# Choices, gates and outputs taken 128 tokens at a time, with another order of VectorE's work, in a fused attention and product-key expert kernel

## The chip, the cores and the metric

The kernel runs as one program on the 8 cores of one Trainium2 chip, each core on 1,024 of the 8,192 tokens (2 batches of 512 positions). The metric is the device time of the slowest core in microseconds (us). The engines are TensorE (PE in the rows; PEld is its weight load), VectorE (DVE), ScalarE (ACT), GpSimd (POOL) and SyncE (SP), whose queue issues the transfers.

## The reference

```python
x = x + local_attention(layernorm(x), Wq, bq, Wk, bk, Wv, bv)      # window of 5 positions
# feed-forward: product-key experts, on u = layernorm(x), 256 columns
xn  = (u - mean) * rsqrt(var + eps) * gamma + beta                 # statistics over all tokens
q   = (xn @ w_q.T)                                                 # 2 sides, 8 heads, 128 wide
sim = einsum('pbnhd,hkpd->pbnhk', q, keys_p)                       # 64 keys of each side
scores, idx = top_k(sim, 8)                                        # per side and head
all_scores  = scores[0][..., :, None] + scores[1][..., None, :]    # 64 pairs
sc, pk      = top_k(all_scores, 8)
indices     = take_along_axis(all_idx, pk, -1)                     # idx0 * 64 + idx1
hmid = sigmoid(sc) * gelu(einsum('bnd,bnhkd->bnhk', u, down[indices]))
x = x + einsum('bnhk,bnhkd->bnd', hmid, up[indices])
```

The kernel does not gather rows. It multiplies every token with all 4,096 rows of `down` that can be named, applies gelu, multiplies the result with a grid of gates (a token's eight gates per head at the places of its indices, zero elsewhere) and multiplies that with all of `up`.

## The kernel before

Attention and the layer norms run first, in 34 steps of 124 positions (every core needs the statistics of all tokens). At its end SP loads pieces of tables, and the expert stage begins. Its units of work are:

- **hidden(d)**, L806 to L818 (rows of L817): 12 matmuls of 128x256 for one of 16 pieces of `down` and one group of 256 tokens; ScalarE's `gelu` (L971) writes the grid. Each operand is split in a high and a low part, hence three products. Low parts of `down` and `up` stand in scratch memory and are loaded piece by piece, 256 KB each, into rings of four (L483). There are 4 groups, so 64 units.
- **choices** of a tile of 128 tokens: `choice_scores` on TensorE (L769, 8 matmuls), then on VectorE `best_keys` (L1271), `name_keys` (L1277), `best_pairs` (L1292, L1294), `name_pairs` (L1301), `pair_places` (L1307), `pick_keys` (L1314, L1316) and `encode` (L1321 to L1328); TensorE turns the codes (`turn_codes`, L782), ScalarE copies them (L1038 to L1041), GpSimd splits the gates (L616). There are 8 tiles.
- **gates(q)**, rows of L830: 32 small matmuls for 16 tokens, from one-hots that VectorE builds (`one_hots` L1344: `rows_hot`, `cols_hot`; `first_parts` L1355: `cols_gate`). VectorE's `weigh` (L1375, `grid<-grid,both`) multiplies them into the grid. There are 64 units. The next gates wait for it, since there is one result buffer.
- **add_up**, rows of L799: 12 matmuls of 128x256 for one piece of `up`. ScalarE rounds the grid's slice (L994, `wgt_hi`), GpSimd subtracts for the low part (L608, `wgt_lo`; in the last group VectorE does, L1364). There are 64 units.

The order of each engine is written out: rounds r = -2 to 4 of 16 steps each. In round r the choices of group r+2, the gates of group r+1 and the outputs of group r are made, with hidden units in rounds -2 to 1. So add_up of a group begins when all 16 gates of it are done. On TensorE a step is (scores), hidden, gates, add_up; on VectorE it is weigh, one-hots, parts, and then a share of the choices. Ahead of round -2 TensorE makes most column sums (`most_sums`), hidden(0) to hidden(2), the last two sums (L743, which wait for VectorE's `last_added`), then hidden(3) to hidden(6). VectorE's normalization waits for these sums, ScalarE's `group_scaled(0)` (L959) for it and for gelu(5), the first scores for that. Splitting `up` (ScalarE L938, GpSimd L584, store L517) lies in round -2.

Of the kernel before, what the change touches and what calls it, by code (L numbers as in the profile page):

```python
# [19 lines left out]
def window_attention_peer_kernel(  # L20
# [26 lines left out]
    P = 128  # L47
# [31 lines left out]
    with ctx:  # L79
# [123 lines left out]
        wgt_hi = [t[:, :, :].rearrange("p k n -> p (k n)")[:, 0:CS * GT].rearrange("p (c t) -> p c t", c=CS) for t in wv_parts]  # L203
        wgt_lo = [sb(f"wgt_lo{i}", [P, CS, GT], f32r) for i in range(2)]

        a_hi, a_lo = [t[:, :, :].rearrange("p c t -> p (c t)").rearrange("p (c n) -> p c n", c=HC) for t in wgt_lo]
# [4 lines left out]
        stage = stage.rearrange("p (n e) -> p n e", n=ST)  # L211

# [41 lines left out]
        up_in = [sem(f"up_in{i}") for i in range(4)]  # L254
        out_done = [sem(f"out_done{i}") for i in range(2)]
# [76 lines left out]
        hits_ready = sem("hits_ready")  # L332
        first_ready = sem("first_ready")
# [45 lines left out]
        def hidden_at(r, s_):  # L379

            if r == -2:
                left = ST - AHEAD
                return [AHEAD + k for k in range(left) if (ST * (k + 1) - 1) // left == s_]
            d = ST * (r + 2) + s_ - 1
            return [d] if ST <= d < ST * GROUPS else []
# [9 lines left out]
        CODES_AT = (TS + 2, 2)  # L395
        INPUT_AT = TS + 4
        SPLIT_AT = (TS + 5, 5)
        TANH_AT = 7
        SPREAD_AT = 6
# [3 lines left out]
        def _(sp):  # L403
# [76 lines left out]
            def load_lo(ring, landed, scratch, used, n):  # L480

                wait(sp, used, n - 3)
                sp.dma_start(ring[n % 4][:, :].bitcast(f32), scratch[n % ST, :, :]).then_inc(landed[n % 4], 16)  # L483

            def load_residual(g, at, stored):

                wait(sp, out_done[at], stored)
                sp.dma_start(xres[at][:, :, :], x2_t[GT * g:GT * (g + 1), :].rearrange("(u p) d -> p u d", p=P)
                             ).then_inc(xres_in[at], 16)

            def experts(half, par):
                r = 2 * half + par
                for s_ in range(ST):
                    if s_ == 0 and is_group(r - 1):
                        wait(sp, y_added, r)
                        sp.dma_start(out_t[GT * (r - 1):GT * r, :].rearrange("(u p) d -> p u d", p=P),
                                     xres[1 - par][:, :, :]).then_inc(out_done[1 - par], 16)
                    for d in hidden_at(r, s_):
                        if d + 3 < ST * GROUPS:
                            load_lo(down_lo, down_in, down_lo_d, hid_done, d + 3)  # L500
                    if r == -2:
                        store_up(s_)
                    if r == -1 and s_ == 0:
                        for i in range(4):
                            sp.wait_ge(up_out[i], 16 * ST // 4)
                    n = ST * r + s_ + 3
                    if 0 <= n < ST * GROUPS:
                        load_lo(up_lo, up_in, up_lo_d, y_done, n)
                    if s_ == 2 and r >= -1 and is_group(r + 3):
                        load_choices(r + 3)  # L510
                    if s_ == 8 and is_group(r + 1):
                        load_residual(r + 1, 1 - par, 16 * (half + par))

            def store_up(n):

                sp.wait_ge(table_split, ST + n + 1)
                sp.dma_start(up_lo_d[n, :, :], up_lo[n % 4][:, :].bitcast(f32)).then_inc(up_out[n % 4], 16)  # L517
            for i in range(4):
                sp.wait_ge(down_out[i], 16 * ST // 4)
            for n in range(AHEAD + 3):  # L520
                load_lo(down_lo, down_in, down_lo_d, hid_done, n)
            rounds(-2, GROUPS, experts)
            for par in range(2):
                sp.wait_ge(out_done[par], 16 * GROUPS // 2)
# [3 lines left out]
        def _(pool):  # L528
# [58 lines left out]
            def experts(half, par):  # L587
                r = 2 * half + par
                for s_ in range(ST):
                    if is_group(r + 1) and s_ == SPLIT_AT[1]:  # L590
                        split_gates(2 * (r + 1) + 1, 1)
                    if is_group(r + 2) and s_ == SPLIT_AT[0]:
                        split_gates(2 * (r + 2), 0)
                    if is_group(r) and r != GROUPS - 1:
                        split_weights(ST * r + s_, s_)
                    if r == -2:
                        pool.wait_ge(table_rounded, ST + s_ + 1)
                        if s_ >= 4:
                            pool.wait_ge(up_out[s_ % 4], 16 * (s_ // 4))
                        split_table(up_lo[s_ % 4], up_hi, s_)  # L600

            def split_weights(d, s_):

                wait(pool, wgt_rounded, d + 1)
                wait(pool, y_done, d - 1)
# [873 lines left out]
```

## Time and profile before

| | |
|---|---|
| median of 3 runs | 566.95 us (558.97 to 568.51) |
| profiled execution | 558.91 us, span of its slowest core (core 1) 557.1 us |
| spans of the other cores | 543.6 to 557.0 us |
| mean granted TensorE clock, cores 0 to 3 / 4 to 7 | 0.909 / 0.942 |
| busy TensorE / VectorE / ScalarE / GpSimd | 90% / 84% / 53% / 42% |
| bytes moved | 69.14 MB |

All rows below are of core 1. Busy shares of TensorE count pipelined matmuls to modelled ends, so the work is best read from the starts in the chain of waits.

### The profile page before, as it was taken

How to read it: one execution, taken by the hardware profiler on the slowest of the kernel's cores; microseconds unless marked ns; L12 is line 12 of the kernel's file. 1: busy time of each engine (PE TensorE's matmuls, PEld its weight loads, DVE VectorE, ACT ScalarE, POOL GpSimd, SP SyncE). 2: the span in 40 equal slices, each digit the busy share in tenths (PEclk: the TensorE clock that was granted, in tenths of full speed). 3: DMA queues.
4: the chain of work that ended last, by engine and by line, in shares of the span. 5: the costliest groups of instructions: out<-in, count | busy, mean ns of one | idle time of the engine just before them, and what ended most of it. 6: DMA issues, size and time to landing. Idle time of an engine off the chain costs nothing.

```text
span 557.1 us, 14725 instructions; the slowest of 8 cores (543.6 to 557.1 us)
## 1 busy us (share of the span) xinstructions
PE 502.5 (90%) x5240; PEld 454.2 (82%) x5240; DVE 470.0 (84%) x1978; ACT 295.0 (53%) x728; POOL 235.9 (42%) x200
## 2 busy tenths in 40 slices
PE   3899799999999999699676969999999999888897
PEld 3899698898999989587556767998989989777797
DVE  2689799999988999938899798996878979999733
ACT  2389789899888888336522133342433424422232
POOL 3206587787866776407520001332322324344400
PEclk9599999999999999699787786888888899989999
DMA  7023665646532420036562232434334444334362
GB/s 176 33 74 112 213 184 166 202 135 212 167 115 76 132 96 1 1 114 191 171 189 76 79 114 87 138 120 131 116 98 152 131 122 150 94 92 120 96 188 97
DMA packets 46681, 69.14 MB, mean 124 GB/s; under 512 B 5264, under 2 KB 21648, under 8 KB 46608
## 3 DMA queue, kind: packets, MB, share of 16 engines
q1 hardware_dynamic: 46064, 67.67, 39.8%
q8 instruction: 42, 0.69, 0.5%
q10 hardware_dynamic: 544, 0.52, 0.3%
q14 instruction: 31, 0.25, 0.1%
HBM read 56.64 MB, written 11.53 MB: 122 GB/s over the span
## 4 chain that ended last, share of the span: by engine, by line
PE 49%; DVE 37%; issue 5%; DMA 3%; SPq 2%; ACT 2%; POOL 1%; DVEq 1%; POOLq 0%; ACTq 0%
PE bank L799 16%; PE bank L817 13%; PE bank L769 4%; DVE rows_hot L1344 4%; PE both L830 4%; DVE flat L1129 3%; PE bank L706 3%; DVE grid L1375 3%; DVE bst L1144 3%; PE bank L691 2%; DVE flat L1173 2%; DVE topi L1277 2%; DVE flat L1193 2%; DVE ln_lo L1185 2%; PE bank L721 2%
## 5 line engine op out<-in xcount | busy, mean ns | idle before, releaser
L608 POOL TENSOR_TENSOR wgt_lo<-grid,wgt_hi 128x512 fp32r<-128x512 f32 x48 | 63.6, 1325 | 136.4 <-DVE cols_gate L1355 96.1
L971 ACT ACTIVATE grid<-bank 128x512 f32<-128x512 f32 x64 | 38.1, 598 | 95.1 <-PE bank L817 94.9
L817 PE MATMUL bank<-ln_hi,down_hi 128*128 128x256 f32 x256 | 83.9, 328 | 1.2 <-DMA down_lo<-down_lo_scratch 1.2
L799 PE MATMUL bank<-up_hi,wgt_hi 128*128 128x256 f32 x256 | 81.1, 317 | 2.7 <-POOL wgt_lo L608 1.8
L994 ACT ACTIVATE wgt_hi<-grid 128x512 fp32r<-128x512 f32 x64 | 40.4, 632 | 76.2 <-PE bank L799 75.5
L817 PE MATMUL bank<-ln_lo,down_hi 128*128 128x256 f32 x256 | 78.7, 307 | 0.0
L817 PE MATMUL bank<-ln_hi,down_lo 128*128 128x256 f32 x256 | 78.7, 307 | 0.0
L799 PE MATMUL bank<-up_lo,wgt_hi 128*128 128x256 f32 x256 | 74.3, 290 | 0.0
L799 PE MATMUL bank<-up_hi,wgt_lo 128*128 128x256 f32 x256 | 74.2, 290 | 0.0
L691 PE MATMUL bank<-ln_hi,wgt_lo 128*128 128x256 f32 x272 | 59.3, 302 | 4.4 <-DVE ln_lo L1185 2.9
L817 PEld LDWEIGHTS bank<-ln_hi,down_hi 128*128 128x128 f32 x256 | 56.3, 220 | 4.0 <-DMA down_lo<-down_lo_scratch 2.2
L817 PEld LDWEIGHTS bank<-ln_lo,down_hi 128*128 128x128 f32 x256 | 56.5, 221 | 1.4 <-issue 1.4
L578 POOL TENSOR_TENSOR room<-room,flat 128x512 f32<-128x512 f32 x31 | 39.7, 1281 | 41.1 <-DVE flat L1173 41.1
L799 PEld LDWEIGHTS bank<-up_hi,wgt_hi 128*128 128x128 f32 x256 | 51.0, 199 | 6.8 <-POOL wgt_lo L608 2.8
L817 PEld LDWEIGHTS bank<-ln_hi,down_lo 128*128 128x128 f32 x256 | 56.4, 220 | 0.0
L830 PEld LDWEIGHTS both<-cols_gate,rows_hot 64*128 64x128 f16 x2048 | 31.1, 94 | 30.8 <-issue 25.9
L706 PE MATMUL bank<-wgt_hi,ln_hi 128*128 128x258 f32 x272 | 54.4, 297 | 0.9 <-DVE flat L1233 0.9
L830 PE MATMUL both<-cols_gate,rows_hot 64*128 64x32 f16 x2048 | 36.8, 175 | 19.6 <-DVE grid L1375 19.2
L1375 DVE TENSOR_TENSOR grid<-grid,both 128x512 f32<-128x512 f32 x64 | 43.3, 677 | 13.1 <-PE both L830 9.6
L1344 DVE TENSOR_TENSOR rows_hot<-iota_rows,codesT 128x1024 f16<-128x1024 f16 x64 | 52.9, 827 | 0.0
L691 PEld LDWEIGHTS bank<-ln_hi,wgt_lo 128*128 128x128 f32 x272 | 44.9, 193 | 9.3 <-DVE ln_lo L1185 8.7
L799 PEld LDWEIGHTS bank<-up_lo,wgt_hi 128*128 128x128 f32 x256 | 51.4, 201 | 0.3 <-issue 0.3
(152 smaller groups left out, 1374.4 us busy)
## 6 DMA issues: line engine op xcount, KB each, us to landing
down_lo<-down_lo_scratch SPq DMA_DIRECT2D x64, 256.0 KB, 2.9
up_lo<-up_lo_scratch SPq DMA_DIRECT2D x64, 256.0 KB, 2.7
flat<-x_tiles SPq DMA_DIRECT2D x34, 256.0 KB, 3.5
grid<-down_t SPq DMA_DIRECT2D x16, 256.0 KB, 4.9
down_lo_scratch<-down_lo SPq DMA_DIRECT2D x16, 256.0 KB, 4.4
grid<-up_c SPq DMA_DIRECT2D x16, 256.0 KB, 4.8
up_lo_scratch<-up_lo SPq DMA_DIRECT2D x16, 256.0 KB, 2.6
flat<-w_query SPq DMA_DIRECT2D x4, 512.0 KB, 5.1
```

The lines of the kernel that those rows point to most:

```text
L578: g.tensor_tensor(acc_mid[:, 0, :], acc_mid[:, 0, :], l2, ALU.add).then_inc(stats_added, 1)
L608: g.tensor_tensor(wgt_lo[s_ % 2][:, :, :].rearrange(tokens, b=ST), grid[d // ST % 2][:, :, s_, :, :].rearrange("p b c t -> p c b t"), wgt_ ...
L691: last = mm(ps_g[:, m, :], w, x_, start=(t_ == 0), stop=(t_ == len(terms) - 1))
L706: last = mm(ps_v[b], x_, w, start=(t_ == 0), stop=(t_ == len(terms) - 1))
L769: last = mm(ps_sim[m][:, :], lnbT[:, c, n % 2 * P:(n % 2 + 1) * P], fold[:, c, m * 512:(m + 1) * 512], start=(c == 0), stop=(c == HC - 1))
L799: last = mm(ps_y[:, u, :], w, t_, start=(s_ == 0 and m == 0), stop=(s_ == ST - 1 and m == len(terms) - 1))
L817: last = mm(ps_hid[s_ % 2][:, c * GT:(c + 1) * GT], w, x_, start=(m == 0), stop=(m == len(terms) - 1))
L830: last = mm(ps_gate[:, t % 2, j, :], rows_hot[s_ % 2][side, j // 2, :, j % 2], cols_gate[s_ % 2][side, m, j // 2, :, j % 2], start=(m == 0 ...
L971: a(grid[d // ST % 2][:, :, d % ST, :, :].rearrange("p b c t -> p c b t"), ps_hid[d % 2][:, :].rearrange("p (c b t) -> p c b t", c=CS, b=S ...
L994: a(wgt_hi[s_ % 2][:, :, :].rearrange(tokens, b=ST), grid[r % 2][:, :, s_, :, :].rearrange("p b c t -> p c b t"), ACT.Copy).then_inc(wgt_r ...
L1344: last = v.tensor_tensor(hits[s_ % 2][:, :, :, :], iota[:, :, :].unsqueeze(1).broadcast_to(shape), codesT[u][:, a_, j:j + PS].rearrange("p ...
L1375: v.tensor_tensor(block_, block_, ps_gate[:, :, :, :].rearrange("p h j n -> p n j h"), ALU.mult).then_inc(gated, 1)
```

## The change

The turn is now a tile's eighth. Turns T = 8p + b run from -4 to 79; in turn T TensorE makes gates(T-8) and, after it, add_up(T-17), and a tile's choices begin four turns before turn 8p. An add_up unit takes 128 tokens and two pieces of `up` (still 12 matmuls), so each tile runs through all 16 pieces: the low parts of `up` are loaded 6 times in pairs, and for the last two tiles once more into the room of `down_hi`, 112 loads for 64. `finish` and the stores of the output are by tile. The first five splits of `up` stand ahead of the turns on ScalarE, GpSimd (after a wait for `last_added`) and SP. On VectorE a turn is weigh, the steps of the choices that read two SBUF operands, `cols_hot`, `rows_hot`, `cols_gate`, and then searches. Hidden units are placed by a table of turns.

```diff
+        def hidden_at(turn):
+            pieces = [(FIRST + (8 - FIRST) * k // (ST - AHEAD), AHEAD + k) for k in range(ST - AHEAD)]
+            pieces += [(SECOND + (2 * ST - 8 - SECOND) * k // ST, ST + k) for k in range(ST)]
+            pieces += [(ST * g - TS + 1 + k, ST * g + k) for g in range(2, GROUPS) for k in range(ST)]
+            return [d for at, d in pieces if at == turn]
+        def up_piece(k):
+            return (k + ST // 2) % ST
+        def up_tables(turn):
+            left = ST - UP_EARLY
+            return [UP_EARLY + k for k in range(left) if FIRST + k * (6 - FIRST) // left == turn]
+        FIRST, SECOND = -4, 10
+        SCORES_AT = 2
+        INPUT_AT = 4
+        SPREAD_AT, TANH_AT, PLACES_AT = 2, 3, 4
+        CODES_AT, SPLIT_AT = 6, 7
+        UP_EARLY = 5
+        LAST = TILES - 2
...
 # SP
             for i in range(4):
                 sp.wait_ge(down_out[i], 16 * ST // 4)
+            for n in range(UP_EARLY):
+                store_up(n)                      # waits table_split, ST + n + 1
             for n in range(AHEAD + 3):
-                load_lo(down_lo, down_in, down_lo_d, hid_done, n)
-            rounds(-2, GROUPS, experts)
+                load_down_lo(n)
+            turns(experts)
+            def load_up_lo(m):
+                wait(sp, y_done, m - 1)
+                for n in (2 * m, 2 * m + 1):
+                    sp.dma_start(up_lo[n % 4][:, :].bitcast(f32), up_lo_d[n % ST, :, :]).then_inc(up_in[n % 4], 16)
...
 # GpSimd
-            rounds(-2, GROUPS - 1, experts)
+            pool.wait_ge(last_added, 2)
+            for n in range(UP_EARLY):
+                split_up(n)
+            turns(experts)
...
 # TensorE
+            def experts(turn, p, b):
+                if is_tile(p + 1) and b == SCORES_AT:
+                    choice_scores(p + 1)
+                if b == 0 and is_tile(p - 3):
+                    add_up(TS * (p - 2) - 1)
+                if p % 2 == 0 and is_group(p // 2 + 1) and b == INPUT_AT:
+                    group_input(p // 2 + 1)
+                for d in hidden_at(turn):
+                    hidden(d)
+                if is_tile(p - 1):
+                    gates(TS * (p - 1) + b)
+                if is_tile(p) and b == CODES_AT:
+                    turn_codes(p)
+                if b > 0 and is_tile(p - 2):
+                    add_up(TS * (p - 2) + b - 1)
...
             for d in range(BEFORE_SUMS, AHEAD):
                 hidden(d)
-            rounds(-2, GROUPS, experts)
+            choice_scores(0)
+            turns(experts)
+            add_up(TS * TILES - 1)
...
 # ScalarE
+            for k in range(UP_EARLY):
+                round_table(up_hi, up_piece(k), up_staged)
             for d in range(AHEAD - 1):
                 gelu(d)
...
+            def experts(turn, p, b):
+                if p % 2 == 0 and is_group(p // 2 + 1) and b == INPUT_AT:
+                    group_high(p // 2 + 1)
+                    group_scaled(p // 2 + 1)
+                if is_tile(p) and b == PLACES_AT:
+                    copy_places(p)
+                if is_tile(p - 2):
+                    round_weights(TS * (p - 2) + b)
+                for d in hidden_at(turn):
+                    gelu(d)
+                if is_tile(p) and b == CODES_AT:
+                    copy_codes(p, p % 2)
+                for k in up_tables(turn):
+                    round_table(up_hi, up_piece(k), up_staged)
...
 # VectorE
+            def experts(turn, p, b):
+                if b == 1 and is_tile(p - 3):
+                    finish(p - 3)
+                q = TS * (p - 1) + b - 1
+                if 0 <= q < ST * GROUPS:
+                    weigh(q)
+                n, k = (turn - FIRST) // TS, (turn - FIRST) % TS
+                if is_tile(n) and k == 6:
+                    add_pairs(n)
+                if is_tile(n - 1) and k < 3:
+                    (pair_places, pick_keys, encode)[k](n - 1)
+                if 0 <= q + 2 < ST * GROUPS:
+                    one_hots(q + 2, (q + 2) // TS, (q + 2) % TS)
+                    first_parts(q + 2, (q + 2) // TS, (q + 2) % TS)
+                if is_tile(p - 2) and p - 2 >= LAST:
+                    split_last(TS * (p - 2) + b)
+                if p % 2 == 0 and is_group(p // 2 + 1) and b == INPUT_AT:
+                    group_low(p // 2 + 1)
+                if is_tile(n):
+                    choices[k](n)
+            choices = (lambda n: best_keys(n, 0, range(NH)),
+                       lambda n: name_keys(n, 0, range(2)),
+                       lambda n: None,
+                       lambda n: name_keys(n, 0, range(2, NH)),
+                       lambda n: best_keys(n, 1, range(NH)),
+                       lambda n: name_keys(n, 1, range(NH)),
+                       best_pairs, lambda n: name_pairs(n, range(NH)))
```

Two places of the order follow. The first is SP's queue at the end of attention: L483 (L508 in the changed kernel) loads low parts of `down`, L517 (L560) stores those of `up`. Before:

```order
L425 DMA flat<-x_tiles 128x512 x2
L483 DMA down_lo<-down_lo_scratch 128x512 x10
L517 DMA up_lo_scratch<-up_lo 128x512
L483 DMA down_lo<-down_lo_scratch 128x512
L517 DMA up_lo_scratch<-up_lo 128x512 x2
```

Changed:

```order
L450 DMA flat<-x_tiles 128x512 x2
L560 DMA up_lo_scratch<-up_lo 128x512 x5
L508 DMA down_lo<-down_lo_scratch 128x512 x11
L560 DMA up_lo_scratch<-up_lo 128x512 x2
L508 DMA down_lo<-down_lo_scratch 128x512
```

Five stores of `up` now stand ahead of every load of `down`'s low parts. The second place is VectorE's queue where a tile's keys are picked and its codes made, beside the one-hots of an earlier tile. Before:

```order
L1375 TENSOR_TENSOR grid<-grid,both 128x512
L1344 TENSOR_TENSOR rows_hot<-iota_rows,codesT 128x1024
L1344 TENSOR_TENSOR cols_hot<-iota_cols,codesT 128x256
L1355 TENSOR_TENSOR cols_gate<-cols_hot,gate_parts 128x512
L1314 TENSOR_TENSOR room<-places,iota_keys 128x1024
L1316 TENSOR_TENSOR room<-room 128x1024
L1375 TENSOR_TENSOR grid<-grid,both 128x512
```

Changed:

```order
L1290 TENSOR_TENSOR ln_lo<-bank,ln_hi 128x512
L1316 MAX top<-bank 128x8 x8
L1425 TENSOR_TENSOR grid<-grid,both 128x512
L1364 TENSOR_TENSOR room<-places,iota_keys 128x1024
L1366 TENSOR_TENSOR room<-room 128x1024
L1396 TENSOR_TENSOR cols_hot<-iota_cols,codesT 128x256
L1396 TENSOR_TENSOR rows_hot<-iota_rows,codesT 128x1024
L1407 TENSOR_TENSOR cols_gate<-cols_hot,gate_parts 128x512
L1323 MAX_INDEX topi<-top,bank 128x8 x2
L1425 TENSOR_TENSOR grid<-grid,both 128x512
```

Picking keys now stands between weigh and the one-hots, the column one-hots are ahead of the row one-hots, and the low part of the next group's input (L1290, L1245 before) is ahead of the next tile's searches.

## Rows read from the trace of the kernel before

**Rows 1.** Busy time by stage: us, then PE, PEld, DVE, ACT, POOL; last TensorE's granted clock, DMA share, GB/s.

```profile
233.70:282.50 48.80, 42.50 (x240) 34.55 (x240) 35.94 (x193) 23.58 (x48) 22.24 (x17) 0.87 0.49 156
282.50:349.30 66.80, 54.01 (x807) 45.22 (x807) 59.81 (x246) 17.75 (x41) 2.19 (x3) 0.75 0.33 101
349.30:482.40 133.10, 132.88 (x1762) 120.77 (x1762) 115.81 (x458) 48.63 (x101) 44.04 (x36) 0.87 0.41 126
482.40:524.50 42.10, 33.80 (x685) 30.02 (x684) 40.34 (x66) 10.95 (x22) 18.98 (x17) 0.96 0.34 102
524.50:554.50 30.00, 28.34 (x216) 26.48 (x216) 12.98 (x19) 10.11 (x16) 1.20 (x1) 1.00 0.49 141
```

**Rows 2.** Chain that ended last, from 225 us: start, us, what.

```profile
228.98 1.23 POOL room L580
...
233.82 6.49 PE bank L817 x36
...
248.01 3.71 PE bank L769 x8
```

**Rows 3.** SP's queue in order of time, and landing times of the loads of `down_lo`.

```profile
200.02 46.74 SPq L483 DMA_DIRECT2D down_lo<-down_lo_scratch  x7
...
DMA to landing us min/median/max: 2.5/2.9/4.8
```

**Rows 4.** VectorE's last addition of sums (it signals `last_added`), and GpSimd's splits of `up`.

```profile
237.33 0.42 DVE L1111 TENSOR_TENSOR flat<-flat 128x256 f32<-128x256 f32 x1
...
254.37 9.38 POOL L584 TENSOR_TENSOR up_lo<-grid,up_hi 128x512 fp32r<-128x512 f32 x7 [4.00 <-ACT up_hi L938]
```

**Rows 5.** VectorE in order of time: ends of the first tile's choices.

```profile
261.09 1.34 DVE L1308 TENSOR_SCALAR pos<-besti 128x64 uint32<-128x64 uint32 x1
...
268.85 0.28 DVE L1328 SCALAR_TENSOR_TENSOR codes<-upper,part 128x128 f32<-128x128 f32 x1
```

**Rows 6.** TensorE in order of time, round -2, with the idle time before a row.

```profile
269.19 0.90 PE L782 MATMUL bank<-ident,codes 128*128 128x128 f32 x3 [3.68 <-DVE codes L1328]
...
272.36 0.41 PE L817 MATMUL bank<-ln_lo,down_hi 128*128 128x256 f32 x1
272.57 0.41 PE L817 MATMUL bank<-ln_hi,down_lo 128*128 128x256 f32 x1
```

**Rows 7.** Chain of waits, round -1: searches, and a step with scores.

```profile
294.91 1.69 DVE topi L1277 x9
...
303.46 1.11 DVE best L1294 x8
...
309.32 4.72 PE bank L769 x8
314.04 1.60 PE bank L817 x12
```

**Rows 8.** Chain of waits, rounds 0 and 1: a step of TensorE at either level of clock.

```profile
379.45 1.60 PE bank L817 x12
...
383.37 1.60 PE bank L817 x12
...
450.77 1.43 PE bank L817 x12
...
454.31 1.43 PE bank L817 x12
```

**Rows 9.** VectorE in order of time: a step of round 0, from weigh to the first search.

```profile
359.05 0.67 DVE L1375 TENSOR_TENSOR grid<-grid,both 128x512 f32<-128x512 f32 x1
...
360.90 0.49 DVE L1271 MAX8 top<-bank 128x8 f32<-128x64 f32 x3
```

**Rows 10.** Round 2: GpSimd's split, and VectorE's row one-hots beside it.

```profile
501.86 1.27 POOL L608 TENSOR_TENSOR wgt_lo<-grid,wgt_hi 128x512 fp32r<-128x512 f32 x1 [1.39 <-DVE cols_gate L1355]
...
502.21 1.48 DVE L1344 TENSOR_TENSOR rows_hot<-iota_rows,codesT 128x1024 f16<-128x1024 f16 x1
```

**Rows 11.** Windows as in the first group: the densest transfers.

```profile
280.00:285.00 5.00, 4.80 (x49) 2.84 (x47) 4.76 (x12) 0.46 (x2) 2.18 (x2) 0.81 0.84 268
```

More of the change, by code:

```diff
@@ L254, in window_attention_peer_kernel @@
         up_in = [sem(f"up_in{i}") for i in range(4)]
+        last_in = [sem(f"last_in{i}") for i in range(4)]
         out_done = [sem(f"out_done{i}") for i in range(2)]
@@ L377, in stored, with is_tile, turns @@
             return len([m for m in range(OWN) if m <= n and m % 2 == n % 2])
[L379 to L385, printed above, removed]
+        def hidden_at(turn):
[3 more added lines that the diff above has]
+            return [d for at, d in pieces if at == turn]
+        def is_tile(t):
+            return 0 <= t < TILES
+        def turns(body):
+            for turn in range(FIRST, TS * (TILES + 2)):
+                body(turn, turn // TS, turn % TS)
+        def up_piece(k):
[3 more added lines that the diff above has]
+            return [UP_EARLY + k for k in range(left) if FIRST + k * (6 - FIRST) // left == turn]
         def rounds(first, last, body):
@@ L478, in _ @@
             rounds(-2, STEPS + 3, attention)
[L480 to L512, printed above, removed]
@@ new lines, in store_tile @@
+            def store_tile(t):
+                wait(sp, y_added, t + 1)
+                sp.dma_start(out_t[P * t:P * (t + 1), :], xres[t // 2 % 2][:, t % 2, :]).then_inc(out_done[t // 2 % 2], 16)
+            def experts(turn, p, b):
+                for d in hidden_at(turn):
+                    if d + 3 < ST * GROUPS:
+                        load_down_lo(d + 3)
+                for n in up_tables(turn):
+                    store_up(n)
+                if turn == 2 * TS - 2:
+                    for i in range(4):
+                        sp.wait_ge(up_out[i], 16 * ST // 4)
+                    load_up_lo(0)
+                m = TS * (p - 2) + b + 1
+                if 0 < m < TS * LAST:
+                    load_up_lo(m)
+                if p == TILES - 1 and b > 0:
+                    for n in range((b - 1) * ST // 7, b * ST // 7):
+                        load_last(n)
+                if p % 2 == 0 and b == 4 and 2 <= p // 2 + 2 < GROUPS + 0 and p >= 0:
+                    load_choices(p // 2 + 2)
+                if p % 2 == 1 and b == 0 and is_group(p // 2):
+                    load_residual(p // 2)
+                if b == 2 and is_tile(p - 3):
+                    store_tile(p - 3)
@@ L1376, in weigh @@
                                 ALU.mult).then_inc(gated, 1)
-            def experts(half, par):
-                r = 2 * half + par
-                for s_ in range(ST):
-                    u = s_ // TS
-                    if s_ == 1 and is_group(r - 1):
-                        finish(r - 1, half if par else half - 1, 1 - par)
-                    g, b = (r + 1, s_ + 1) if s_ < ST - 1 else (r + 2, 0)
-                    q = ST * (r + 1) + s_ - 1
-                    if 0 <= q < ST * GROUPS:
-                        weigh(q)
-                    if is_group(g):
-                        one_hots(ST * g + b, 2 * g + b // TS, b)
-                        first_parts(ST * g + b, 2 * g + b // TS, b)
-                    if r == GROUPS - 1:
-                        split_last(ST * r + s_, s_, r % 2)
-                    if is_group(r + 3) and s_ == INPUT_AT:
-                        group_low(r + 3)
-                    n = 2 * (r + 2) + u - (1 if s_ % TS < 2 else 0)
-                    if (s_ >= 2 and is_group(r + 2)) or (s_ < 2 and is_group(r + 1)):
-                        choices[(s_ - 2) % TS](n)
```

257 lines of the change are left out of this document (113 added, 144 removed).

## The prediction

> **What bounds the kernel now.** I first read the busy time by stage [rows 1]. From the first hidden product at 233.7 us to the end, TensorE is busy 291.5 of 320.8 us; it is idle 6.3, 12.8, 0.2, 8.3 and 1.7 us in the five stages. So the whole expert stage is bound by TensorE, apart from round -1 (282.5 to 349.3, gates without outputs) and round 2 (482.4 to 524.5, gates and outputs without hidden products), where VectorE is busy 90% and 96%. The 29.3 us of idle TensorE are all that any other order can win: the change takes no matmul away. Next, the chain from 225 us on [rows 2]: the sums of GpSimd free TensorE, hidden products start at 233.8, the normalized input is there at 248.0 and the first scores start. Nothing in that chain waits for a transfer, because SP issued the loads of `down`'s low parts at 200 us [rows 3].
>
> **The start.** SP's five stores of `up` now stand ahead of those loads, and each waits for a split on GpSimd, which waits for `last_added`. That signal comes at 237.75 [rows 4]. Five splits at 1.24 (the GpSimd additions of the same size start 1.23 to 1.34 apart [rows 2, 4]) end at 244.1; a store's issue and a load's landing of 2.9 [rows 3] put the first low part at 247.2. TensorE's queue has hidden(0) ahead of the last sums, so the sums, the norm, the scores and everything behind move with it: **+13.5 us**. Bounds: +12.7 with splits at 1.23 and the shortest landing of 2.5, less a us if SP issues faster, so +11.5; +16 with splits at 1.34 and a landing of 4.8. Nothing covers it: what VectorE and ScalarE have next waits for the sums or for hidden products.
>
> **Start to first gates**, 48.8 us before (233.7 to 282.5). Scores begin 14.3 us after the start [rows 2], so at 261.5. VectorE made the first tile's choices in 19 us, 250.1 to 269.1, of which 4.6 was waiting for GpSimd's splits: `pos` (L1308) took 1.34 [rows 5], and 0.2 where GpSimd was idle. Five early splits remove about half of that. VectorE is at `pair_places` near 273. There it meets the new order: in turn 4 `group_low(1)` stands ahead of the second tile's searches, and it needs ScalarE's `group_high(1)`, TensorE's transposes of turn 4 and, ahead of these, the scores of the second tile (turn 2) and hidden(11) and (12), whose loads stand behind stores of `up` in SP's queue. I come to 284 for it, so VectorE idles about 11 us. `copy_places` is behind it on ScalarE, then keys and codes: codes at 291, gates(0) at 295 (codes to gates 3.9, transposes 0.9, copies 1.2, one-hots and parts 1.3). The interval is 48 us, **-1**: the second tile's choices are no longer in it, but that gain is spent on the wait. Bounds -6 (the wait is half as long) to +2 (matmuls at half the clock: after 3.68 us idle they started 0.21 apart, as in [rows 6], against 0.12).
>
> **First gates to first output product**, 66.8 before: 17 steps. Now 9 to 10 turns. A turn of VectorE is 1.85 for weigh, one-hots and parts [rows 9], and a tile's choices are 24 searches for greatest at 0.14 and 24 for places at 0.20 (1.11 and 1.69 for eight [rows 7]) and 5 of SBUF steps, 13 in all. Turns 7 to 16 hold 10 one-hots (1.25), 8 weighs (0.6) and 15.4 of choices, 33 us, and one turn with scores. That costs 5 more: scores 4.72 and two hidden products at 1.60 lie between two gates [rows 7], and VectorE has nothing else to do. With 1 us for the first output product, 39 us, **-28**, so outputs begin at 334 (349.3 before).
>
> **First output to last hidden product**, 133.1 before, bound by TensorE. From there to turn 56 there are 38 full steps, one more gate, two more outputs, five scores, five turned codes, two inputs. A full step is 3.92 at the granted clock of 0.81 and 3.54 at 1.0 [rows 8]; scores 4.2 and 3.4. At 0.81 that is 149 + 4 + 21 + 3 + 1 for a turn without a hidden product = 178. As before I let the clock rise at 442: 108 us at 0.81, the other 70 times 0.905: 171.6 us, **+38.5**. VectorE needs 30 in eight turns and TensorE 32.4 even at the full clock, so it stays TensorE's.
>
> **Tail**, 71.4 before (482.4 to 553.8). Turns 57 to 71 hold 15 gates and VectorE's 27.9 for them, 9 of the last tile's choices, eight splits of its own at 0.6, two finishes at 0.4, and 2 us of blocking and waiting for codes: 44.5. Then ten outputs at 1.57, 15.7. Together 60.2, **-11.2**. Two gains are in it: GpSimd's split of 1.27 no longer meets the row one-hots (1.48 instead of 0.69 [rows 10]), since it runs under searches and weigh, and ten output products are left at the end instead of 18.
>
> The finish and the last store handle half the bytes, -0.5. **Sum**: 13.5 - 1 - 28 + 38.5 - 11 - 0.5 = +11.7 us. Against the profiled execution's 558.9 that is **571 us**. This execution is 8 us below the shown median; runs near 567 and near 559 both occur, so 579 would be the same sum on the other.
>
> Of edits with little in them: column one-hots first hides a wait of 0.03 to 0.05 between them and the parts, in 64 turns 2 us, half where VectorE bounds. More loads: 112 against 64 of `up`, 12.6 MB. In full turns three loads of 256 KB in 3.55 us are 221 GB/s, below the 268 that one stretch shows [rows 11]; an output's load is issued when the unit two before it ends, 5.5 us ahead, and lands in 2.9 to 4.8. They hide.
>
> **Rivals.**
> *A, the start is paid back* (slower or faster by under 2%, about what a measurement of this kernel can tell from no change). If the wait in turn 4 is 5 us and not 11, and TensorE idles less in the gate stages than I count, the sum falls to between -5 and +7: 554 to 566. For it: VectorE's balanced turns; against: TensorE idles only 29.3 us in all, and I already leave it 30.
> *B, faster.* VectorE's order removes nearly all idle time in both gate stages: 29.3 - 5 = 24 won, 13.5 lost, -11: 548. It decides from 25 us of idle time removed, which would need gates of the first tile by 282; VectorE's 19 us of first choices [rows 5] and the delayed scores forbid that.
> *C, transfers bind.* In turns 57 to 63 two loads for outputs and 2.3 of the last table in 3.6 us ask for 313 GB/s, over the 268 shown [rows 11]; and output loads have one turn of lead instead of three. With 0.3 us lost on each of 48 units, 14, and 4 in those turns: 589. Against it speaks that a load of 256 KB lands in 4.8 at worst [rows 3], 0.7 before it is due; I give it 0.10. The Trainium skill (DMA: Bandwidth & Descriptors, Measured) gives about 358 GB/s for a core whose neighbour streams too; an estimate from that page would hide turns 57 to 63 and leave C only the lead.
> *D, no delay at the start*: if the loads were in flight earlier than the order of SP's queue says, all falls by 13.5 to 557. Only the wait on the split stands for it, and it is plain in the order; this is within A's range and its chance.
>
> **Chances.** Forecast 0.63 (564 to 580), A with D 0.23, B 0.04, C 0.10. The limit of 2% is 11.2 us, so the forecast lies across it: 0.42 of its 0.63 above. Slower by over 2%: 0.42 + 0.10 = 0.52. Within: 0.21 + 0.23 = 0.44. Faster: 0.04. The range 558 to 586 leaves out B, the lower part of A and the upper part of C; it takes in the bounds of the start (-3.5 to +2.5), of the first choices (-5 to +3), the tail (±3) and an execution at the upper level.
>
> **What would show it.** In the changed trace: the first row of hidden products near 247 released by a transfer, not 234; scores near 261.5; VectorE idle some 10 us ahead of L1290 near 284; gates from 295; outputs from 334 (VectorE-bound until then, scores on the chain once); full steps of 3.92 or 3.54 until about 506; row one-hots at 0.69 throughout; last output product near 566. Wrong if hidden products start by 236, if outputs start before 325, or if output products wait for `up_lo`.

## The result and the profile after

The changed kernel takes **578.73 us** in the median of 10 runs (571.39 to 595.2), the kernel before, beside it, 563.53 us (10 runs, 558.34 to 575.86). The ratio is **1.025**, 95% interval 1.016 to 1.035: slower, though the interval leaves open whether by over 2%. The profiled execution took 576.99 us, its slowest core, core 0, 575.1 us of that; all that follows is of core 0 unless another is named. (In some executions one die, cores 0 to 3 or 4 to 7, runs longer at a lower clock: medians are over all executions, ratios leave these out, and experiments 1 and 7 had too few others for a ratio.)

Busy time by stage of the changed kernel, columns as in [rows 1]: first hidden product to first gates, to the first output product, to the last hidden product, to the end of the outputs. The last row is the third stage again, on core 4.

```profile
247.40:296.70 49.30, 37.23 (x231) 32.17 (x231) 22.63 (x120) 19.50 (x41) 15.22 (x12) 0.87 0.48 157
296.70:336.20 39.50, 30.84 (x452) 25.46 (x452) 31.72 (x152) 9.18 (x21) 2.51 (x3) 0.69 0.32 100
336.20:508.80 172.60, 169.55 (x2218) 151.39 (x2215) 136.93 (x569) 61.38 (x128) 52.48 (x45) 0.88 0.60 181
508.80:572.20 63.40, 49.29 (x805) 45.10 (x804) 47.95 (x127) 17.34 (x33) 9.25 (x8) 0.95 0.48 139
...
337.10:503.50 166.40, 159.46 (x2225) 142.22 (x2216) 137.50 (x573) 61.41 (x128) 53.13 (x45) 1.00 0.70 189
```

The start is 13.7 us late, the stage of gates without outputs is 27.3 us shorter, the full stage 39.5 longer (172.6 against 133.1), the tail 8 shorter. TensorE is idle 12.1, 8.7, 3.1 and 14.1 us, 37.9 in all, where 29.3 stood before.

The chain that ended last (start, us, what):

```profile
243.58 3.68 DMA down_lo<-down_lo_scratch
247.40 5.92 PE bank L870 x36
...
261.02 3.70 PE bank L816 x8
...
285.98 0.70 DVE ln_lo L1290
...
336.24 1.82 PE bank L852 x12
338.05 4.20 PE bank L816 x8
342.25 1.60 PE bank L870 x12
343.85 0.50 PE both L883 x32
344.36 1.82 PE bank L852 x12
...
367.07 4.04 DMA up_lo<-up_lo_scratch
...
453.29 1.43 PE bank L870 x12
454.72 0.50 PE both L883 x32
455.22 1.63 PE bank L852 x12
```

Where [rows 2] had GpSimd's sums ahead of the hidden products, a load of `down`'s low part stands there now, and a load of `up`'s low part is on the chain in the full stage. A full step is 1.60 + 0.50 + 1.82 = 3.92 us, later 1.43 + 0.50 + 1.63 = 3.56, at granted clocks of 0.81 and 1.00, close to the steps of [rows 8]. SP's queue (first two lines, against [rows 3]) and VectorE ahead of the first group's low part:

```profile
238.40 5.14 SPq L560 DMA_DIRECT2D up_lo_scratch<-up_lo  x5
243.58 16.19 SPq L508 DMA_DIRECT2D down_lo<-down_lo_scratch  x10
...
285.98 0.69 DVE L1290 TENSOR_TENSOR ln_lo<-bank,ln_hi 128x512 fp32r<-128x512 f32 x1 [10.61 <-ACT ln_hi L992]
```

What TensorE waited for (us in total, times, longest), core 0, and then core 4, which had the full clock in the full stage:

```profile
PE both L883 <- DVE grid L1425: 10.7, 10, 3.4
PE bank L852 <- DMA up_lo<-up_lo_scratch: 6.9, 6, 2.7
PE bank L829 <- DVE codes L1378: 5.6, 3, 3.1
...
PE bank L852 <- DMA up_lo<-up_lo_scratch: 10.8, 10, 1.9
```

Loads on core 0 over the whole execution: what, how many, KB each, median us from issue to landing; [rows 3] had 2.9.

```profile
up_lo<-up_lo_scratch SPq DMA_DIRECT2D x96, 256.0 KB, 3.6
down_lo<-down_lo_scratch SPq DMA_DIRECT2D x64, 256.0 KB, 3.7
...
down_hi<-up_lo_scratch SPq DMA_DIRECT2D x16, 256.0 KB, 5.8
```

### The profile page after: what moved, and what is told of

Read it like the earlier page. It is cut to its first block, busy times and chain, and to the rows that moved or that the text cites. A ratio compares the mean times of both kernels' runs of the same rounds, so it can differ in the third digit from the quotient of the medians.

```text
span 575.1 us, 14796 instructions; the slowest of 8 cores (565.6 to 575.1 us)
## 1 busy us (share of the span) xinstructions
PE 496.6 (86%) x5240; PEld 449.4 (78%) x5240; DVE 448.6 (78%) x1982; ACT 294.1 (51%) x728; POOL 233.0 (41%) x200
## 4 chain that ended last, share of the span: by engine, by line
PE 40%; DVE 10%; DMA 4%; issue 3%; ACT 1%; POOL 1%; SPq 0%; DVEq 0%; POOLq 0%; ACTq 0%
PE bank L870 15%; PE bank L852 14%; PE bank L816 6%; PE both L883 4%; DMA up_lo<-up_lo_scratch 2%; DVE grid L1425 2%; DVE cols_gate L1407 1%; DMA down_lo<-down_lo_scratch 1%; DVE topi L1323 1%; POOL up_lo L630 1%; PE bank L829 1%; DVE cols_hot L1396 1%; DVE wgt_lo L1415 1%; DVE besti L1351 1%; DVE room L1364 0%
## 5 line engine op out<-in xcount | busy, mean ns | idle before, releaser
L653 POOL TENSOR_TENSOR wgt_lo<-grid,wgt_hi 128x512 fp32r<-128x512 f32 x48 | 61.9, 1290 | 142.0 <-DVE cols_gate L1407 89.3
L870 PE MATMUL bank<-ln_hi,down_hi 128*128 128x256 f32 x256 | 82.7, 323 | 20.6 <-DMA down_lo<-down_lo_scratch 18.4
L870 PE MATMUL bank<-ln_lo,down_hi 128*128 128x256 f32 x256 | 77.0, 301 | 0.0
L870 PE MATMUL bank<-ln_hi,down_lo 128*128 128x256 f32 x256 | 76.8, 300 | 0.0
L870 PEld LDWEIGHTS bank<-ln_hi,down_hi 128*128 128x128 f32 x256 | 54.6, 213 | 23.5 <-issue 18.9
L852 PEld LDWEIGHTS bank<-up_hi,wgt_hi 128*128 128x128 f32 x256 | 51.5, 201 | 12.6 <-issue 10.0
L852 PE MATMUL bank<-up_lo,wgt_hi 128*128 128x256 f32 x192 | 56.9, 296 | 0.0
L870 PEld LDWEIGHTS bank<-ln_lo,down_hi 128*128 128x128 f32 x256 | 54.8, 214 | 2.2 <-issue 2.2
L870 PEld LDWEIGHTS bank<-ln_hi,down_lo 128*128 128x128 f32 x256 | 54.7, 214 | 0.0
L852 PEld LDWEIGHTS bank<-up_hi,wgt_lo 128*128 128x128 f32 x256 | 52.0, 203 | 0.0
L883 PEld LDWEIGHTS both<-cols_gate,rows_hot 64*128 64x128 f16 x2048 | 30.8, 94 | 23.4 <-issue 13.9
L883 PE MATMUL both<-cols_gate,rows_hot 64*128 64x32 f16 x2048 | 36.7, 175 | 14.0 <-DVE grid L1425 10.7
L602 POOL TENSOR_TENSOR flat<-flat 128x512 f32<-128x512 f32 x34 | 43.8, 1289 | 10.6 <-ACT flat L965 10.5
```

What stands on the lines that cost most here:

```text
L602: g.tensor_tensor(xb, xb, bv_sb[:, :].unsqueeze(1).broadcast_to([P, NB, H]), ALU.add).then_inc(xb_ready, 1)
L653: g.tensor_tensor(wgt_lo[m % 2][:, :, :].rearrange("p x (b t) -> p x b t", b=TS), of_unit(m), wgt_hi[m % 2].rearrange("p x (b t) -> p x b ...
L852: last = mm(ps_y[:, t % 2, :], w[:, x, :], t_, start=(b == 0 and x == 0 and k == 0), stop=(b == TS - 1 and x == 2 * CS - 1 and k == 2))
L870: last = mm(ps_hid[s_ % 2][:, c * GT:(c + 1) * GT], w, x_, start=(m == 0), stop=(m == len(terms) - 1))
L883: last = mm(ps_gate[:, t % 2, j, :], rows_hot[s_ % 2][side, j // 2, :, j % 2], cols_gate[s_ % 2][side, m, j // 2, :, j % 2], start=(m == 0 ...
```

## Experiments

The theory: three things hold the new layout back, and the layout is not one of them. The stores of `up` ahead of the loads delay the start (some 14 us); VectorE's wait for ScalarE ahead of L1290 delays the first gates; the loads of `up`'s low parts, half as many again, bind where TensorE has its full clock. Rivals stand in each expectation. "Marks" are the starts of the first hidden product, first gates, first output product, last hidden product and last output product, on the slowest core.

**1. Loads first.** SP issues six loads of `down`'s low parts, then stores and loads in turn.

```
-            for n in range(UP_EARLY):
-                store_up(n)
-            for n in range(AHEAD + 3):
+            for n in range(6):
                 load_down_lo(n)
+            store_up(0)
...
```

> The changed kernel with six loads of down's low parts put ahead of the five early stores of up on SP, and the other four between them. My theory (the late start costs 13.5 us and nothing gives it back): hidden products start at 233 to 236 instead of 247.4, first scores at about 248 instead of 261.0, and all later marks move by 11 to 13.5, so the ratio to the kernel before falls from 1.025 to 1.000 to 1.006. Rival (the start is hidden anyway, the loss comes from transfers or from the order of turns): the first marks move, the first output product and the end move by less than 5 us, ratio 1.017 or more.

Measured: 565.23 us median (6 runs, lowest 558.86) against 559.38 of the kernel before. Marks 235.4, 286.1, 324.7, 495.0, 555.5: each 10.6 to 16.7 us ahead of the changed kernel's (the last two are also helped by the clock: 0.96 on this core, 0.90 on that one). Only SP's order differs, so the delay of the start is its doing, and it is worth about what the sum gave it.

**2. The start alone.** The kernel before, with the five early splits and stores of `up` put ahead in the same way on ScalarE, GpSimd and SP (SP's lines are shown), and the pieces of `up` taken in the changed kernel's order.

```
+            for n in range(UP_EARLY):
+                store_up(n)
             for n in range(AHEAD + 3):
...
```

> The kernel before with the late start alone: five splits of up ahead of the rounds on ScalarE, GpSimd and SP, as in the changed kernel, and nothing else. My theory: hidden products start at 247, scores at 261, everything moves by 13.5, less up to 2 that VectorE's first choices gain where GpSimd's splits no longer meet them: ratio 1.019 to 1.025. Rival (the start matters only together with the turns): ratio under 1.01.

Measured: 571.47 us (4 runs), ratio 1.022 (1.008 to 1.035). First hidden product at 249.8 (233.7 before), last output product at 565.4 (553.5). The early splits and stores alone cost 2%. That is most of the change's 2.5% by these ratios, and somewhat over half of it where cores of like clock are compared (last section).

**3. Without the loads of `up`.**

```
-                if 0 < m < TS * LAST:
+                if 0 < m < 2:
                     load_up_lo(m)
...
```

TensorE's waits for these loads go with them, and the products of the first six tiles, from the third unit on, read stale low parts.

> The changed kernel that loads low parts of up for the first two output units only and uses the stale ones for the other units of tiles 0 to 5 (this part of the result is left wrong); 92 of the 112 loads are gone, the 16 of the last table stay. Theory that the waits in the chain (4.0, 3.9 and 5.4 us on transfers, of which some 2, 2 and 3 us are idle TensorE) are all that transfers cost: first output to last hidden product shortens by 3 to 4 us, the tail by 3, ratio 1.012 to 1.018. Rival (transfers bind more widely, also through late loads of down): 10 us or more, ratio below 1.008. Other rival (TensorE waits for something else at the same time): under 2 us.

Measured: 563.07 us (10 runs), ratio 1.007 (1.004 to 1.009), some 10 us less than the changed kernel. The stages of the theory add up to 6 or 7; the first rival's 10 or more, and below 1.008, is what came. Its third and fourth stage, and the landing that is left:

```profile
338.90:499.40 160.50, 158.27 (x2222) 141.84 (x2215) 137.48 (x573) 61.33 (x128) 53.16 (x45) 1.00 0.24 70
499.40:558.60 59.20, 48.62 (x805) 44.66 (x804) 48.16 (x127) 17.34 (x33) 9.26 (x8) 0.97 0.25 80
...
down_lo<-down_lo_scratch SPq DMA_DIRECT2D x64, 256.0 KB, 2.7
```

Against core 4 of the changed kernel: 160.5 instead of 166.4 us in the full stage, at a clock of 1.00 in both. In the tail 59.2 instead of 64.1, but at 0.97 against 0.92, so part of those 4.9 us can be the clock's; core 4 waits 5.8 us for loads of `up` there. So the transfers did not hide.

**4. VectorE's order undone.** Row one-hots ahead of columns, and the choices' steps with SBUF operands (sums of pairs, places, picks, encoding) behind the parts instead of ahead of the one-hots.

```
-                for hits, ... in ((cols_hot, ...), (rows_hot, ...)):
+                for hits, ... in ((rows_hot, ...), (cols_hot, ...)):
...
-                (those steps of the choices)
                 one_hots(...); first_parts(...)
+                (those steps of the choices)
```

> The changed kernel with VectorE's order as before within a turn: row one-hots ahead of column one-hots, and the steps of the choices with two SBUF operands behind the parts. Theory (that order is worth little, since outputs and hidden products are bound by TensorE): at most 3 us slower, in the stretch of gates without outputs and in the tail, ratio 1.025 to 1.031. Rival (it is what holds the tile-wise pipeline up): 6 us or more, above 1.036.

Measured: 599.27 us (4 runs), ratio 1.069 (1.056 to 1.081), 4.2% above the changed kernel. I had expected at most 0.6%. Two runs take it apart.

**5. Rows first only.**

> The changed kernel with VectorE's one-hots of rows ahead of those of columns again, all else as changed. Theory (in e4_vector_order_undone the steps of the choices, moved behind the parts, carried the loss, since the encoding then comes late and TensorE stands at turn_codes): 1.024 to 1.032, at most 4 us over the changed kernel. Rival (the column one-hots come 1.1 us later each turn, weigh's gates with them, and TensorE waits for it): 1.045 or more.

Measured: 574.48 us (4 runs), ratio 1.026 (1.022 to 1.030): the same as the changed kernel. Which one-hots come first is worth nothing that can be measured.

**6. The choices' steps behind the parts only.**

> The changed kernel with the SBUF steps of the choices (sums of pairs, places, picks, encoding) behind the one-hots and parts of the turn, ahead of the searches, and the one-hots in the changed order. Theory (this is what carried the loss of e4_vector_order_undone): 1.052 to 1.068, with TensorE waiting some 20 us for the codes and about 30 us for what follows from them. Rival (the order of one-hots carried it): 1.022 to 1.035.

Measured: 594.45 us (4 runs), ratio 1.061 (1.055 to 1.067). This carries most of the loss of experiment 4. TensorE's, GpSimd's and ScalarE's waits:

```profile
PE bank L829 <- DVE codes L1378: 21.5, 8, 3.4
...
POOL wgt_lo L653 <- ACT wgt_hi L1034: 81.9, 26, 6.9
...
ACT codesT L1083 <- PE bank L829: 28.6, 8, 4.7
```

`encode` and `turn_codes` (L829) stand in the same turn. With the encoding behind one-hots and parts, TensorE stands still in every one of the eight tiles, where it did in three.

**7. The same, with `turn_codes` behind `add_up`.**

```
-                if is_tile(p) and b == CODES_AT:
-                    turn_codes(p)
                 if b > 0 and is_tile(p - 2):
                     add_up(TS * (p - 2) + b - 1)
+                if is_tile(p) and b == CODES_AT:
+                    turn_codes(p)
```

> e9_choices_behind_parts, and TensorE turns the codes behind the turn's add_up instead of ahead of it. Theory (what the late encoding costs is TensorE standing at the turn of the codes, 21.5 us in 8 waits on the critical chain, with a ready add_up of some 3.4 us behind it): most of that is filled, 15 to 22 us less than e9, 1.022 to 1.035 times the kernel before. Rival (the late codes cost by what follows from them: ScalarE's copies, GpSimd's gate parts, VectorE's gates, the weights' roundings): TensorE waits for gates or weights instead, and it stays above 1.048.

Measured: 588.51 us median, 577.89 to 592.09 (4 runs). Six of the profiled execution's cores took 569.0 to 575.5 us, the other two, at a clock of 0.90, 579.5 and 584.0; experiment 6 had 581.9 to 592.8 over its eight. Waits of TensorE on core 3:

```profile
PE bank L829 <- DVE codes L1378: 9.9, 7, 2.5
```

The median speaks for the rival. Cores of like clock do not: those between 0.925 and 0.95 took 584.7 us in experiment 6 (19 cores) and 572.1 here (21 cores), 12.6 less, and TensorE's waits for `grid` are as they were (12.2 us in 11 against 12.4 in 13). So filling that wait brings back some 12 us, less than the theory's 15 to 22. With four executions, and so wide apart, I take it as likely, not as shown.

**8. The start mended.** Experiment 1, and three steps moved: the second tile is scored one turn earlier, ScalarE copies places ahead of `group_high`, VectorE's `group_low` stands behind its choices of the turn.

```
-                if is_tile(p + 1) and b == SCORES_AT:
+                if is_tile(p + 1) and b == (SCORES_AT if p > 0 else SCORES_AT - 1):
                     choice_scores(p + 1)
...
                 if p % 2 == 0 and is_group(p // 2 + 1) and b == INPUT_AT:
                     group_high(p // 2 + 1)
                     group_scaled(p // 2 + 1)
+                    if is_tile(p):
+                        copy_places(p)
-                if is_tile(p) and b == PLACES_AT:
+                elif is_tile(p) and b == PLACES_AT:
                     copy_places(p)
...
-                (group_low here)
                 if is_tile(n):
                     choices[k](n)
+                (group_low here)
```

> The changed kernel with the loads of down's low parts ahead of the early stores (as in e1_loads_first) and three steps of the start moved: TensorE scores the second tile one turn earlier, ScalarE copies places ahead of its rounding of the next group, VectorE writes the group's low part behind its searches of that turn. Theory (the wait of VectorE of some 11 us ahead of the first group's low part, ended by ScalarE, holds the first gates back): hidden layer from 235.5, first gates from 281 to 283 instead of 286, and the whole 1.000 to 1.007 times the kernel before. Rival (the first gates are held by VectorE's sum of steps and not by that wait): first gates at 286 as in e1_loads_first, and 1.008 to 1.014.

Measured: **550.97 us** (4 runs), ratio **0.984** (0.980 to 0.989): faster than both kernels, and better than the theory's 1.000 to 1.007. Marks 232.9, 278.1, 316.5, 481.2, 546.8. VectorE's wait and two stages:

```profile
268.43 0.69 DVE L1299 TENSOR_TENSOR ln_lo<-bank,ln_hi 128x512 fp32r<-128x512 f32 x1 [5.95 <-ACT ln_hi L999]
...
232.90:278.10 45.20, 36.99 (x232) 31.52 (x233) 28.52 (x137) 19.57 (x41) 21.28 (x17) 0.92 0.62 184
...
316.50:481.20 164.70, 158.90 (x2222) 142.06 (x2215) 137.25 (x563) 61.42 (x128) 51.77 (x45) 1.00 0.62 190
```

Of the 25.4 us to the changed kernel's last output product (572.2), 14.5 are the start, 4.1 the first interval, 1.1 the second and 7.9 the full stage, less 2.2 in the tail. The three moved steps were not taken apart, so which of them shortens the first interval is not shown.

**9. The mended steps, with the stores first as in the change.**

> e5_start_mended with SP's queue as in the changed kernel: the five early stores of up ahead of all loads of down's low parts. Theory (the late loads and the three moved steps cost apart from each other): hidden layer from 247, first gates at 290 to 292, 12 to 15 us more than e5_start_mended, 1.005 to 1.012 times the kernel before. Rival (with the second tile scored ahead of the hidden layer, the late loads stand beside the searches and delay the gates little): first gates at 284 or earlier, 0.988 to 0.998.

Measured: 567.68 us (5 runs), ratio 1.016 (1.007 to 1.026). Marks 248.6, 294.0, 332.3, 498.1, 562.9. The last output product stands 16.1 us behind experiment 8's, the first hidden product 15.7: the late start is carried through undiminished. Between these two kernels nothing but SP's order differs. Against the changed kernel the moved steps give 3.9 us from start to gates (45.4 instead of 49.3).

**10. A longer lead for the loads.** Experiment 8, and each tile's last `add_up` behind the next turn's hidden layer and gates.

```
-                if b == 0 and is_tile(p - 3):
-                    add_up(TS * (p - 2) - 1)
...
-                if b > 0 and is_tile(p - 2):
+                if 0 <= TS * (p - 2) + b - 1 < TS * TILES:
                     add_up(TS * (p - 2) + b - 1)
```

> e5_start_mended, and add_up of a tile's last unit stands behind the next turn's hidden layer and gates like every other add_up, so that no two add_up stand next to each other on TensorE and a load of up's low parts always has a whole turn. Theory (the loads cost about 10 us because one turn in eight gives them half the lead): 4 to 7 us less than e5_start_mended, 0.990 to 0.998 times the kernel before. Rival (the waits are of the loads at large, or move to the next tile's first add_up, which now follows VectorE's finish closely): less than 2 us from e5_start_mended, 1.000 to 1.007.

Measured: 549.59 us (4 runs), ratio 0.981 (0.976 to 0.986), 1.4 us from experiment 8, within both intervals. TensorE's waits for these loads fell from 10.0 us in 7 to 6.4 in 3 on the slowest cores, and from 5.8 to 10.4 us to 4.3 to 7.9 over all eight, so the short lead of one turn in eight does make waits. The time shows little of it: 1.4 us by the medians, 2.4 by the cores at 0.95 and over (546.6 and 544.2), and not the 4 to 7 of the theory.

**11. The mended kernel without the loads of `up`.**

> e5_start_mended without the loads of up's low parts beyond the first four: the products read what stands in the four buffers (stale low parts), all else as there. Theory (the loads cost by TensorE's waits, some 10 us in 7 at full clock, and by the down loads that queue beside them): 6 to 9 us less than e5_start_mended, 0.968 to 0.975 times the kernel before. Rival (in e3_no_up_loads part of the gain was the granted clock, which e5_start_mended has at 1.00 in the middle stage already): less than 4 us, 0.978 to 0.985.

Measured: 544.1 us (4 runs), ratio 0.973 (0.966 to 0.979), 6.9 us below experiment 8, as the theory had it. Here too the products read stale low parts. Its full stage:

```profile
320.30:480.50 160.20, 158.31 (x2221) 141.91 (x2215) 137.71 (x571) 61.41 (x128) 52.54 (x45) 1.00 0.24 70
```

TensorE's busy time is as in experiment 8 (158.3 against 158.9); 3.9 of its 5.8 us of idle time are gone. The clock is 1.00 in both, so in this stage it is the transfers' price and not the clock's.

**12. Experiment 10 with `turn_codes` behind `add_up`.**

> e7_start_and_lead, and TensorE turns the codes behind the turn's add_up. Theory (TensorE's waits for the codes, 4.4 us in 5 there, are filled by add_up, and what follows is not late): 1 to 4 us less, 0.974 to 0.980 times the kernel before. Rival (the next tile's gates come later by the 3.4 us of add_up in each tile, and TensorE waits for them): 5 us more or worse, above 0.988.

Measured: 548.33 us (4 runs), ratio 0.983 (0.980 to 0.986), the same as experiment 10. Its mark of the last output product is 543.3 against 544.7. TensorE's waits for the codes fell, from 4.4 us in 5 to 2.8 in 2 on the slowest cores, but that is too little to show in the time; the theory's 1 to 4 us are not confirmed, and the rival's 5 us more are excluded.

## Why the prediction was right, and where it was not

- **The start**, +13.5 us, first low part at 247.2: 247.40, released by the load that begins at 243.58. Experiments 1, 2 and 9 show the same 12 to 16 us by the marks of the first hidden product from three sides.
- **Start to first gates**, -1 with some 11 us of waiting ahead of L1290 at 284: 49.3 us instead of 48.8, so +0.5, and a wait of 10.61 that ends at 285.98. The mechanism was right; experiment 8 shortened the wait to 5.95 and the interval to 45.2.
- **First gates to first output**, 39 us: 39.5.
- **First output to last hidden product**, 171.6 at a clock of 0.81 and then 1.0: 172.6, by the steps foreseen, 3.92 and 3.56. This fits core 0. On core 4, at full clock throughout, my steps give 178 x 0.905 = 161; it took 166.4, and experiments 3 and 11, without the loads, 160.5 and 160.2. In this stage core 0 waited 0.8 us for loads of `up`, in 2 waits, and core 4 5.1 us in 6. So the good agreement on core 0 is in part luck: its slower steps covered transfers that I had wrong.
- **Tail**, 60.2: 63.4, and 59.2 in experiment 3. TensorE waited 6.1 us for loads of `up` there, in 4 waits; the estimate beside rival C, by which turns 57 to 63 are hidden, did not hold.
- **The sum** of 571 us against 577.0: the stages add 0.2 (start), 1.5, 0.5, 1.0 and 3.2 (tail), 6.4 in all.
- **"They hide" is the step that failed.** The loads land in 3.6 us, not 2.9 (those of the last table in 5.8), the slowest ones in the full stage in 5.8, not 4.8, and cost some 10 us in the changed kernel (experiment 3) and 7 in the mended one (experiment 11). "If output products wait for `up_lo`" was one of my signs of being wrong, and it came: 6.9 us in 6 waits. I compared a rate with the densest five us [rows 11] and took the landing from the lighter traffic of the kernel before [rows 3]. The lead of 5.5 us is not there in every turn either: a tile's last add_up stands directly behind another, and the unit behind the two had its loads issued at 366.71 and was due near 371, 4.3 us later (experiment 10 takes this away). Rival C, at 0.10, had the mechanism, though half of my 18 us for it.
- **VectorE's order** I priced at 2 us, for the one-hots. Their order is worth nothing (experiment 5); that of the choices' steps is worth 3.5% (experiment 6), because a step on TensorE waits for the encoding in the same turn. The sum survived since the change put it where it costs little, not because I saw it.
- **Rival A** (the start paid back) fell with the wait of 10.61 us and the 37.9 us of idle TensorE, **D** with the first row of hidden products. **B** (faster, if the start cost less and gates came by 282) fell for this kernel, but its condition is what experiment 8 made: gates at 278.1, and 0.984. I had taken the delayed scores for fixed, and they could be moved a turn.
- **The chances**: the forecast lay across 2%, as the measured interval does.

What stays open: why the cores of one kernel get the full clock and those of another don't (below), and with it the origin of the 1.6% of experiment 8; which of its three moved steps counts; and the rest of experiment 7. Nor is it shown that the layout itself pays: at a like clock experiment 8 takes what the kernel before takes, and the 48 more loads belong to the layout.

## What to carry to other kernels

Read each queue's order from the first instruction after the change: a store put ahead of a load makes that load wait for whatever the store waits for, and at the start nothing pays it back. Where a hand-off between two engines is written into one turn, the place of the producing step within its turn is a cost of its own, so move the producer to the turn's head or put ready work ahead of the consumer. Take a load's landing time from a stretch as busy as the one it will run in, and compare cores of like clock before crediting an edit with a gain.

## What the runs showed of the hardware

- **Landing times grow with traffic well below the densest rate.** Within the full stage, loads of `down` of 256 KB land in a median of 2.6 us where it moves 70 GB/s (experiment 3), 3.1 at 126 (the kernel before), 4.0 at 181 (changed) and 3.9 at 190 (experiment 8). The Trainium skill (DMA: Bandwidth & Descriptors, Latency and other measured facts) says that memory latency rises from 0.2 us on average to 2 us at high load. The trace agrees in direction, with 1.3 to 1.4 us more; no run here tells the memory's share of that from loads that stand behind each other.
- **The granted clock differs between cores in one execution, and with the kernel.** In the full stage of the kernel before, six cores had 0.87 and two 0.97 and 0.99; of the changed kernel two had 0.88 and six 0.99 to 1.00; of experiment 8 all had 0.99 to 1.00. Cores 0 and 1, 2 and 3, 4 and 5, 6 and 7 go together (in none of the 97 executions do the mean clocks of such a pair differ by more than 0.025): from 345 to 425 us of the kernel before, cores 4 and 5 had 1.00 while 6 and 7 on the same die had 0.81; from 340 to 436 us of the changed one, cores 0 and 1 had 0.81 beside 2 and 3 at 1.00. The low means are made of a long, steady 0.81 (on core 0 of the changed kernel in every stretch of 8 us from 336 to 440) and then 1.00, which is 2.4 GHz. The lower level of 1.2 GHz, 0.50, is another thing: all eight cores of the changed kernel had it from 300 to 304 us, after 4 us in which TensorE was busy 0.6 to 0.9. Ahead of that stage TensorE was busy 30.8 of 39.5 us on core 0 of the changed kernel, and 29.2 of 38.6 on core 4, which had 1.00 all through it; what decides it, no row here tells. Sorted by a core's mean clock, all executions of the experiments give these spans (median us, number of cores):

```
                                  0.95 and over   0.925 to 0.95   0.90 to 0.925
before (three sets, 27 runs)      545.0 (96)      554.0 (4)       555.7 (112)
changed (13 runs)                 564.1 (5)       567.6 (78)      577.0 (6)
1 loads first                     552.0 (25)      554.7 (5)       561.7 (12)
2 the start alone, in before      555.5 (7)       559.7 (3)       567.5 (12)
3 no loads of up                  556.8 (30)      559.2 (44)      569.9 (2)
6 choices' steps behind           -               584.7 (19)      591.5 (10)
7 the same, turn_codes behind     569.1 (1)       572.1 (21)      579.5 (1)
8 mended                          546.6 (31)      548.8 (1)       -
9 mended, stores first            559.8 (18)      561.1 (20)      -
10 a longer lead                  544.2 (27)      547.9 (1)       -
11 mended, no loads of up         537.5 (32)      -               -
```

  (Cores below 0.90 are left out.) A kernel's time is that of its slowest core, and the kernel before nearly always has cores near 0.91. At a like clock the change costs 19 and 21 us by the outer columns (5 and 6 cores of the changed kernel), and 13.6 by the middle one (4 cores of before). Within a column the clocks still differ: in the first, the medians are 0.969 for before, 0.952 for the changed kernel and 0.959 for experiment 8. The kernel before loses 10.7 us from 0.969 to 0.915, 2.0 for each 0.01; with that taken into account, an estimate, the change costs 16 to 19 us in all three columns, and the start in experiment 2 costs 8 to 10. Experiment 8 (546.6) does no better than the kernel before (545.0): its gain of 1.6% is that hardly one of its cores runs below 0.95. SP's order costs 12 to 15 us (changed and experiment 1) and 12 to 13 (9 and 8), the moved steps give 4.3 to 6.5 (experiments 1 and 8, changed and 9), and the loads cost 7 to 9.
- **A lower clock costs less than its share, and least where loads are waited for.** A full step takes 3.92 us at 0.81 and 3.56 at 1.00: 10% more time for 19% less clock. In the full stage of the kernel before, in which TensorE waits for no load, core 1 (0.87) takes 133.1 us and core 4 (1.00) 125.2. Cores 0 and 4 of the changed kernel, also 12% apart in clock, differ by only 6.2 us of 172.6; there core 4 waits 5.1 us for loads and core 0 0.8.
